# Mask loads of samples 0 to 29, taken two samples to a DMA with one signal for both

## The edit

Samples 0 to 29 are loaded by 15 DMAs of 2 MB in place of 30 of 1 MB. One DMA fills two neighbouring slots and adds to one semaphore, for which the conversions of both samples wait. A pair is issued once both slots have been converted. The pieces of samples 30 and 31 stay as they were, and the second half of x is issued behind the pair of samples 2 and 3.

```diff
-        mask_landed = [sem(f"mask_landed{n}") for n in range(SLOTS)]
+        pair_landed = [sem(f"pair_landed{n}") for n in range(SLOTS // 2)]
...
-            def load_mask(b):
+
+            def load_pair(b):
                 if b >= SLOTS:
-                    sp.wait_ge(signs, b - SLOTS + 1)
-                sp.dma_start(raw[:, b % SLOTS, :], mask_v[b, :, :]).then_inc(mask_landed[b % SLOTS], 16)
+                    sp.wait_ge(signs, b - SLOTS + 2)
+                sp.dma_start(raw[:, b % SLOTS:b % SLOTS + 2, :], mask_v[b:b + 2, :, :].rearrange("b p f -> p b f"))\
+                    .then_inc(pair_landed[b % SLOTS // 2], 16)
...
-            for b in range(B - 2):
-                load_mask(b)
+            for b in range(0, B - 2, 2):
+                load_pair(b)
                 if b == 2:
                     sp.dma_start(x_in[:, 1, :], x_v[1, :, :]).then_inc(x_landed[1], 16)
...
             def convert(b):
-                dve.wait_ge(mask_landed[b % SLOTS], 16 * (b // SLOTS) + 16)
+                dve.wait_ge(pair_landed[b % SLOTS // 2], 16 * (b // SLOTS) + 16)
```

## The program it belongs to

```python
# stage 1, with x (32, 32, 512), W (512, 512), coeff (32,), mask (32, 512, 512) int32
sign = (2 * mask - 1).astype(x.dtype)
x = x + einsum('bsi,oi->bso', x, W) + b + einsum('bsi,bio->bso', x, sign) * coeff[:, None, None]
# stage 2, with weights (16, 32, 32) and condition (32,)
x = x + einsum('bct,bcd->bdt', x, weights[condition])
```

## The kernel as it stood

| | before |
|---|---|
| median of 3 runs | 100.02 us (99.97 to 100.04) |
| the profiled execution's own time | 100.22 us |
| its span in the profile | 98.4 us |
| TensorE matmuls busy | 85.7 us (87%) |
| VectorE busy | 55.3 us (56%) |
| ScalarE busy | 27.2 us (28%) |
| share of 16 DMA engines taken by the SyncE queue | 96.5% |
| moved by DMA | 38.96 MB, 396 GB/s over the span |

### Profiler output for the unedited kernel

How to read it: one execution, slowest core, us unless ns; L and a number is a source line. 1 busy time by engine, 2 the same in 40 slices (tenths; PEclk the granted TensorE clock), 3 DMA queues, 4 the chain that set the end, 5 groups by cost and what they waited for, 6 DMA issues and landing times.

```text
span 98.4 us, 1603 instructions
## 1 busy us (share of the span) xinstructions
PE 85.7 (87%) x678; PEld 33.1 (34%) x678; DVE 55.3 (56%) x61; ACT 27.2 (28%) x44; POOL 4.0 (4%) x8
## 2 busy tenths in 40 slices
PE   0069996999999999999999999999977987799960
PEld 0068993221228225532233223323211221123410
DVE  2022228915605991299996755575558555853860
ACT  1402222220026234022242242234222222227720
POOL 3000000000660000000000000000000000000000
PEclk9999999985579999999999999999999999999999
DMA  2999999999999999999999999999999999999974
GB/s 40 390 377 400 416 426 426 420 420 423 426 413 420 423 426 420 416 423 416 423 420 420 420 416 420 423 426 426 410 416 420 426 423 420 400 416 383 399 286 126
DMA packets 6876, 38.96 MB, mean 396 GB/s; under 512 B 805, under 2 KB 1125, under 8 KB 2646
## 3 DMA queue, kind: packets, MB, share of 16 engines
q1 hardware_dynamic: 6784, 38.77, 96.5%
q10 hardware_dynamic: 86, 0.10, 0.3%
HBM read 36.77 MB, written 2.10 MB: 395 GB/s over the span
## 4 chain that ended last, share of the span: by engine, by line
PE 44%; DMA 40%; DVE 11%; issue 2%; DVEq 1%
DMA raw<-in_mask_Bx4096x_ik_dram 35%; PE acc L386 11%; PE acc L381 10%; DVE sgn L277 9%; DMA x<-in_L_cond_W_dram 5%; PE gat L428 4%; PE acc L345 3%; PE mix L401 3%; PE acc L342 2%; PE mix L360 2%; PE gat L451 2%; PE acc L360 2%; PE acc L343 2%; DVE y L295 2%; PE mix L418 1%
## 5 line engine op out<-in xcount | busy, mean ns | idle before, releaser
L277 DVE TENSOR_SCALAR sgn<-raw,twice_c,minus_c 128x2048 f32<-128x2048 int32 x30 | 39.4, 1342 | 14.2 <-DMA raw<-in_mask_Bx4096x_ik_dram 10.7
L386 PE MATMUL acc<-sgn,xT 128*32 128x512 f32 (+1 forms) x256 | 34.3, 603 | 2.8 <-DVE sgn L277 2.7
L381 PE MATMUL acc<-wT,xT 128*32 128x512 f32 (+1 forms) x256 | 34.4, 614 | 0.9 <-DVE xT L265 0.9
L205 ACT ACTIVATE x<-acc 128x512 f32<-128x512 f32 x31 | 18.5, 598 | 49.8 <-PE acc L386 49.8
L386 PEld LDWEIGHTS acc<-sgn,xT 128*32 128x32 f32 x256 | 7.8, 112 | 25.2 <-issue 12.6
L381 PEld LDWEIGHTS acc<-wT,xT 128*32 128x32 f32 x256 | 8.2, 113 | 20.7 <-issue 20.6
L401 PE MATMUL mix<-x,w2r 128*32 128x512 f32 x62 | 8.4, 594 | 0.0
L342 PE MATMUL acc<-ident,x 128*128 128x128 f32 x8 | 2.8, 447 | 5.8 <-DMA x<-in_L_cond_W_dram 5.8
L295 DVE SCALAR_TENSOR_TENSOR y<-bias_all,w2r,mix 128x512 f32<-128x512 f32 (+1 forms) x8 | 5.9, 742 | 1.9 <-PE mix L401 1.9
L252 DVE COPY wT<-acc 128x512 f32<-128x512 f32 x2 | 1.4, 692 | 5.5 <-PE acc L345 2.8
L342 PEld LDWEIGHTS acc<-ident,x 128*128 128x128 f32 x8 | 2.2, 328 | 5.8 <-issue 5.8
(11 more groups left out here) (46 smaller groups left out, 34.5 us busy)
## 6 DMA issues: line engine op xcount, KB each, us to landing
raw<-in_mask_Bx4096x_ik_dram SPq DMA_DIRECT2D x30, 1024.0 KB, 17.4
sgn<-in_x_dram SPq DMA_DIRECT2D x2, 1024.0 KB, 11.4
out_dram<-y SPq DMA_DIRECT2D x7, 256.0 KB, 9.0
raw<-in_mask_Bx4096x_ik_dram SPq DMA_DIRECT2D x3, 512.0 KB, 17.4
x<-in_L_cond_W_dram SPq DMA_DIRECT2D x1, 1024.0 KB, 4.9
raw<-in_mask_Bx4096x_ik_dram SPq DMA_DIRECT2D x1, 256.0 KB, 17.6
raw<-in_mask_Bx4096x_ik_dram SPq DMA_DIRECT2D x2, 128.0 KB, 17.4
out_dram<-y SPq DMA_DIRECT2D x1, 192.0 KB, 2.1
```

The source lines that it names most:

```text
L205: nc.scalar.activation(x1[:, b % SLOTS, :], acc[j][:, :], ACT.Copy).then_inc(x1_ready, 1)
L277: nc.vector.tensor_scalar(sgn[:, b % SLOTS, :], raw[:, b % SLOTS, :], twice_c[:, b:b + 1], minus_c[:, b:b + 1], ALU.mult, ALU.add).then_in ...
L381: nc.tensor.matmul(bank[S * t:S * t + S, 0:w], x_of(g, j, t), wT[:, D * t + lo:D * t + lo + w], start=True, stop=False)
L386: return nc.tensor.matmul(bank[S * t:S * t + S, 0:w], x_of(g, j, t), sgn[:, slot, D * t + lo:D * t + lo + w], start=False, stop=True)
```

## Timing with the edit

Change in run time: +2.1%.

The changed kernel took 102.22 us (median of 6 runs, 102.03 to 102.28), beside 100.06 us (99.97 to 100.14) for the kernel before on the same chip: a ratio of 1.0208, with a 95% interval of 1.0193 to 1.0224, so 2.16 us slower. The profiled execution took 102.26 us, with a span of 100.5 us. Where a run of a kernel lies over 1.5% above that kernel's fastest, it is left out of the ratio, here and in the experiments.

The account below looks back on a forecast made before the run. The prediction took the mask stream to bound the kernel from about 50 us on. The last chain's +2.48 us less 0.25 us regained gave +2.2 us, so 100.02 + 2.2 = 102.2 us, in a range of 101.3 to 102.8 us.

Parts of the forecast that it names:

- The prediction had the mask stream as the bound, at a rate that pairs don't change: From about 50 us on: DMA engines full in nearly every slice, a conversion every 2.48 us, bytes the same.
- A pair is issued later than its first mask was, but the queue doesn't run dry: Mask stream: issue one conversion later; about seven masks outstanding, two slots freed together still leave six.
- The last chain starts one mask's period later, +2.48 us: Stream's end: 28 waits for 29, landing at about 87.3 us, so TensorE's fixed 7.44 us of work starts 2.48 us later.
- Of that 0.25 us comes back at the pieces of the last two samples: End of the chain: pieces of 30 and 31 landed ahead of need; 0.1 to 0.4 us may return, 0.25 us taken.
- Inside the stream the delay costs nothing, as TensorE catches up between pairs: Before the stream's end: even samples usable 2.48 us later, at no cost in time.
- The other side, faster through fewer gaps between DMAs: Mask stream: each mask 0.1 us less, pair 28, 29 lands 2.9 us earlier, 99.6 us; chance of faster by over 0.2%: 0.06.

## Afterwards

### Why the prediction was right

The change made the kernel 2.16 us slower (100.06 to 102.22 us); the prediction was 102.2 us, in a range of 101.3 to 102.8 us, and in this direction.

**The main cause.** Samples 28 and 29 are the last full masks, and with one signal for both, 28 can't be used until 29 has landed too: it was converted at 87.33 us and not at 84.83 us. From its signed part (its products with the signs made of the mask) to the last group's second stage TensorE has a fixed order of work with no gap in which to catch up. With only the last pair joined, and all other masks single, two of four runs showed the same loss (102.16 and 102.25 us, ratio 1.0207, 1.0176 to 1.0239; the change has 1.0208); the other two took 103.80 and 103.88 us, and in the one that was traced a fall of TensorE's clock came on top. With only the signals shared and all 30 DMAs left at 1 MB it took 102.28 us. With 13 pair DMAs for samples 0 to 25 and single masks from 26 on it took 100.13 us against 100.10 us for the kernel before.

**A lower clock early on is not the cause.** In the two profiles TensorE's granted clock from 16 to 30 us was 0.76 before and 0.63 after the change, a difference that the prediction left aside. But the changed kernel took 102.26 us both at a mean clock of 0.949 and at 0.966, and the kernel before took 100.03 us at 0.948 and 99.98 us at 0.983.

**The prediction had the mask stream as the bound, at a rate that pairs don't change.** Held. A mask came every 2.48 us before, and a pair every 4.96 us after. The Trainium skill, page "DMA: Bandwidth & Descriptors", section "Rules for kernel authors", asks for at least 1 MiB in a DMA for the highest bandwidth, and says that the fixed setup cost overlaps when DMAs are issued early. The runs agree: the loads were 1 MB already, about seven of them were outstanding (17.4 us from issue to landing), and doubling them brought no speed (2.48 us for a mask in both kernels).

**A pair is issued later than its first mask was, but the queue doesn't run dry.** Held: the DMA engines stay full to the end of the stream, and from issue to landing 17.2 us pass, as against 17.4 us before. The last pair has landed by 87.33 us, and sample 29 alone was converted from 87.36 us on.

**The last chain starts one mask's period later, +2.48 us.** Held: the signed part of 28 started 2.51 us later (86.23 to 88.74 us).

**Of that 0.25 us comes back at the pieces of the last two samples.** Measured 0.34 us, inside the 0.1 to 0.4 us given, and 2.51 - 0.34 = 2.17 us is the loss. Before, TensorE spent 2.07 us on the signed parts of 30 and 31, because the last pieces were still coming in; after, 1.74 us.

**Inside the stream the delay costs nothing, as TensorE catches up between pairs.** This was said too widely. It holds for the pairs up to 24 and 25, as the kernel of 100.13 us shows. Between the signs of an even sample and those of the next one TensorE has four groups of 0.86 us (signed, linear, signed, linear), 3.44 us. The signed part of 26 starts at 83.76 us in a pair, so that TensorE stands at the signs of 28 at 87.2 us, while a single 28 was used from 86.23 us on in the kernel before: with only 28 and 29 made single the kernel still took 100.77 us, 0.7 us over the kernel before. In the changed kernel this is hidden, because TensorE stands idle for 1.34 us before 28 anyway, so it did not show in the sum. The prediction did not compare the two, and that the sum came out all the same was luck in this place.

**The other side, faster through fewer gaps between DMAs.** That 15 large DMAs bring the last pair in 2.9 us earlier did not occur: the pair was converted from 87.33 us on, where 29 alone was from 87.36 us on.

### What to carry to other kernels

A signal shared by several loads makes the first of them as late as the last. In the middle of a full stream the consumer works that off; at the end there is nothing behind it, and nearly the whole delay stands in the time (2.16 of 2.50 us here), and with more loads joined so does the work that was to be done meanwhile (with the last three joined and TensorE kept busy the kernel took 104.10 us). So where a deep queue already keeps the DMA engines full, make the loads larger only in the body of the stream, and keep the last ones single, from so far back that the consumer has caught up when the final chain begins (here it was enough to keep the last four full masks single; with the last two single 0.7 us stayed). To find such a change's price, follow the last chain back to the landing that releases it, and ask whether that landing moves.

### What the runs showed of the hardware

TensorE's granted clock fell behind waits of 3.06 and 5.56 us, and this made joint landings dearer than the work behind them. With 1.34 us idle before sample 28 (the changed kernel) the clock stayed at 1.00, which is 2.4 GHz. With 3.06 us idle (last pair alone joined, and other masks single) it fell in a run of 103.80 us to 0.51 (1.2 GHz is 0.50) for some 3.3 us, and it fell only when TensorE had been at work again for about 1 us. Another run took 103.88 us, and two took 102.16 and 102.25 us, as the work alone would have it; for these three the clock of this stretch was not recorded. With 5.56 us idle (last three joined) the profiled execution of 106.11 us had a clock of 0.50 from 87.0 to 92.3 us (it had fallen within the wait, between 86 and 86.5 us), and the four runs lay between 105.38 and 107.12 us. Filling that wait with 24 matmuls that nothing reads gave a clock of 1.00 in the same stretch, and 104.10 us. The Trainium skill, page "TensorE: Matmul & The Clock Gate", section "What's actually happening", says that the throttled clock is the default and that activity releases it; the filled and the unfilled wait agree with that.

A wait is not the only thing that a fall stood behind. In the kernel before the clock was 1.00 up to 21 us and 0.50 from 22 to 28 us, and by the trace TensorE had worked without a gap from 16.5 us on; at the fall it was at four matmuls over 16 rows, which took 3.68 us together. Behind it groups of 0.86 us took 1.71 us. A longer or shorter fall there doesn't show in the time (100.03 us at a mean clock of 0.948 over the execution, 99.98 us at 0.983), and what brings it about was not tested.

Not tested by itself is a side effect of the pairs ahead of the last: in the changed kernel the pair 26 and 27 comes late as well, so TensorE idles for 1.34 us before the last pair and not 3.06 us, and its six runs lie between 102.03 and 102.28 us, while the kernel with only the last pair joined had two of four runs near 103.8 us.
